# Graph attention on one core: units of 256 edges in place of 128, packed block numbers, and the additions spread over the loop's step

**Profile.** How to read it: one execution, slowest core, us unless ns; L and a number is a source line. 1 busy time by engine, 2 the same in 40 slices (tenths; PEclk the granted TensorE clock), 3 DMA queues, 4 the chain that set the end, 5 groups by cost and what they waited for, 6 DMA issues and landing times.

```text
span 3343.0 us, 62272 instructions
## 1 busy us (share of the span) xinstructions
PE 2236.1 (67%) x13751; PEld 1529.2 (46%) x13752; DVE 2108.1 (63%) x5544; ACT 1214.7 (36%) x3731; POOL 1583.6 (47%) x1674
## 2 busy tenths in 40 slices
PE   5941113776777777777777777777777777777772
PEld 1321112554555555545555555555555555555451
DVE  7969993665656556565556556555655655565667
ACT  3751101333333333333333333333333333333334
POOL 0000004555555555555555555555555555555550
PEclk9995556899888888888888888888888888888886
DMA  3100002222222222222222222222222222222241
GB/s 89 41 29 0 0 0 63 81 82 83 77 80 82 80 77 78 82 79 78 80 80 78 78 82 78 78 80 78 80 80 78 78 78 80 78 81 81 77 77 42
DMA packets 96067, 234.48 MB, mean 70 GB/s; under 512 B 27889, under 2 KB 40905, under 8 KB 95836
## 3 DMA queue, kind: packets, MB, share of 16 engines
q0 software_dynamic: 79744, 217.75, 23.2%
q1 hardware_dynamic: 16296, 16.43, 1.7%
HBM read 224.41 MB, written 9.66 MB: 70 GB/s over the span
## 4 chain that ended last, share of the span: by engine, by line
DVE 31%; PE 22%; another core or an unknown queue 19%; issue 15%; DVEq 9%; ACT 2%; DMA 1%; ACTq 0%; SPq 0%
DVE sums L1015 8%; PE masked_ps L670 6%; DVE unit_low L981 6%; DVE leaky L964 6%; PE turned_ps L686 4%; DVEq L297 3%; DVE keys_i L852 3%; DVE keys_i L851 3%; PE hidden_ps L599 2%; PE masked_ps L669 2%; DVEq L1015 2%; PE hidden_ps L598 2%; ACT keys_i L526 1%; DVEq L989 1%
## 5 line engine op out<-in xcount | busy, mean ns | idle before, releaser
L407 POOL DMA_INDIRECT rows<-qv_table,index x1660 | 1575.4, 949 | 1218.9 <-issue 510.9
L686 PE MATMUL turned_ps<-rows,keys_i 128*128 128x129 f32 x3320 | 540.8, 312 | 345.3 <-ACT keys_i L538 223.3
L1015 DVE SCALAR_TENSOR_TENSOR sums<-sums,shrink,turned_ps 128x129 f32 x1660 | 580.1, 349 | 303.4 <-DVE sums L1015 69.9
L686 PEld LDWEIGHTS turned_ps<-rows,keys_i 128*128 128x128 f32 x3320 | 464.9, 215 | 661.2 <-DVE sums L1015 488.2
L981 DVE TENSOR_REDUCE unit_low<-masked_ps 128x4 f32<-128x512 f32 x415 | 286.3, 690 | 714.3 <-remote 596.2
L659 PE MATMUL hidden_ps<-onehotT,parts_mem 128*128 128x128 bf16 x4980 | 588.1, 233 | 159.7 <-issue 159.0
L659 PEld LDWEIGHTS hidden_ps<-onehotT,parts_mem 128*128 x4980 | 470.1, 107 | 189.1 <-issue 152.4
L526 ACT ACTIVATE keys_i<-masked_ps,peaks 128x128 f32<-128x128 f32 x1660 | 474.5, 369 | 201.5 <-DVE peaks L989 156.2
L656 PE MATMUL hidden_ps<-identf,rows 128*128 128x128 f32 x1660 | 498.2, 300 | 36.3 <-issue 35.8
L670 PE MATMUL masked_ps<-leaky,w_cols 128*128 128x512 f32 x830 | 513.2, 705 | 0.0
L532 ACT ACTIVATE shrink<-growth 128x4 f32<-128x4 f32 x415 | 85.2, 205 | 1010.7 <-DVE sums L1015 973.7
(11 more groups left out here) (127 smaller groups left out, 1560.5 us busy)
## 6 DMA issues: line engine op xcount, KB each, us to landing
rows<-qv_table,index POOLq DMA_INDIRECT x1660
qv_table<-qv_out SPq DMA_DIRECT2D x49, 128.0 KB, 1.7
out<-x_sb SPq DMA_DIRECT2D x2, 1344.0 KB
recv_mem<-unit_blocks SPq DMA_DIRECT2D x1, 896.0 KB
keys_i<-in_src SPq DMA_DIRECT2D x1, 768.0 KB
keys_i<-in_dst SPq DMA_DIRECT2D x1, 768.0 KB
recv_mem<-in_src SPq DMA_DIRECT2D x1, 604.5 KB
out<-x_sb SPq DMA_DIRECT2D x1, 256.0 KB
```

The costliest lines, as they stand in the source:

```text
L407: g.indirect_dma_start(out=rows[:, j, c, 0:2 * F], out_offset=None, in_=table, in_offset=bass.IndirectOffsetOnAxis(ap=index[:, j, c:c + 1] ...
L686: mm = t.matmul(unit_sums_ps[:, c, :], weights[:, j % 2, c * P:(c + 1) * P], rows[:, j % U, c, F:R], start=True, stop=True)
L1015: v.scalar_tensor_tensor(out=at, in0=at, scalar=shrink[:, j % 2, i:i + 1], in1=unit_sums_ps[:, i, :], op0=ALU.mult, op1=ALU.add).then_inc( ...
```

**Old kernel.**

| | before |
|---|---|
| time, median of 3 runs (lowest to highest) | 3353.02 us (3351.95 to 3353.22) |
| profiled execution: time, span | 3344.7 us, 3343.0 us |
| granted TensorE clock, mean of the span | 0.834 of full speed |
| busy in the span: TensorE matmul, VectorE, GpSimd, ScalarE | 2236.1 us (67%), 2108.1 us (63%), 1583.6 us (47%), 1214.7 us (36%) |
| first gather starts | 514.92 us |
| DMA queue of the gathers | 217.75 MB, 23.2% of 16 engines |

**Computes.**

```python
def reference(x, src, dst, edge_attr_128, W_lin, b_lin, W_att, b_att, w_alpha):
    # N_NODES 6250, F = UNITS = 128; 206250 edges (random pairs both ways, and one loop per node), sorted by dst;
    # edge_attr_128 isn't used by what is computed
    recv, send = src, dst
    n_in, n_out = x[recv], x[send]
    wn_out = n_out @ W_lin + b_lin
    e_ij = leaky_relu_0_2(concat([n_in, n_out], -1) @ W_att + b_att)
    a_ij = (e_ij @ w_alpha)[:, 0]
    a_exp = exp(a_ij - segment_max(a_ij, recv)[recv])
    alpha = a_exp / maximum(segment_sum(a_exp, recv)[recv], 1e-12)
    n_i = segment_sum(alpha[:, None] * wn_out, recv)
    return layernorm(x + elu(n_i))          # mean and variance over the 128 features, eps 1e-5
```

**Patch.** A unit is now 256 edges of one block, two units in a chunk; padding to whole units makes 427 chunks, so 48 more gathers of 128 rows. VectorE packs four block numbers of eight bits into one word (`packed`) ahead of the loop, and `blocks_of` loads one word for two chunks and takes the four numbers out by shifts and masks in registers. The sums of a unit are two matmuls that accumulate in PSUM; the first and the second unit of a chunk have semaphores of their own. VectorE's additions are spread between its other operations; the column of ones that sums the weights comes with the table's rows, now 257 elements long, in place of an operation of VectorE in each chunk (`mark_ones`); the operation for the old peak of a new block (`old_peaks`) is replaced by a Relu on ScalarE (`lessen`). The order of the operations in a step of TensorE, VectorE and ScalarE changes too. Declarations of buffers and semaphores are left out of the diff.

```diff
-    PER = 4
+    PER = 2
+    SUB = C // PER
+    EACH = 4 // PER
...
-    table = nc.dram_tensor("qv_table", [NB * P + 1, 2 * F], F32, kind="Internal").ap()
+    table = nc.dram_tensor("qv_table", [NB * P + 1, R], F32, kind="Internal").ap()
...
-        def blocks_of(engine, i, first, n):
-
-            return nc.values_load_multi_w_load_instructions(
-                blocks[:, bass.ds((i * U + first) * PER, n * PER)], engines=(engine,), min_val=0, max_val=NB - 1,
-                skip_runtime_bounds_check_because="they are counts of blocks, clamped to NB - 1")[1]
+        def blocks_of(engine, i, j):
+
+            word = nc.values_load_multi_w_load_instructions(
+                packed[:, bass.ds((i * U + j) // EACH if isinstance(i, int) else i * (U // EACH) + j // EACH, 1)],
+                engines=(engine,), min_val=0, max_val=(1 << 30) - 1,
+                skip_runtime_bounds_check_because="they are four counts of blocks of eight bits, each below 64")[1][0]
+            units = [nc.s_assert_within(word >> 8 * n & 63, 0, NB - 1,
+                                        skip_runtime_bounds_check_because="they are counts of blocks, clamped to NB - 1")
+                     for n in range(EACH * PER)]
+            return [units[at:at + PER] for at in range(0, EACH * PER, PER)]
...
-                        out=rows[:, j, c, 0:2 * F], out_offset=None, in_=table,
-                        in_offset=bass.IndirectOffsetOnAxis(ap=index[:, j, c:c + 1], axis=0),
-                    ).then_inc(gathered[j], 16)
+                        out=rows[:, j % U, c, :], out_offset=None, in_=table,
+                        in_offset=bass.IndirectOffsetOnAxis(ap=index[:, j % U, c:c + 1], axis=0),
+                    ).then_inc(gathered[j % U], 16)
...
+            def lessen(k, j):
+
                 act.wait_ge(growth_ready, k + 1)
-                if past(k, 2):
-                    act.wait_ge(sums_ready, (k - 1) * PER)
-                a.activation(shrink[:, j % 2, :], growth[:, j % 2, :], ACT.Exp).then_inc(shrink_ready, 1)
+                if past(k, 1):
+                    act.wait_ge(shrink_ready, k)
+                a.activation(eased[:], growth[:, j % 4, :], ACT.Relu).then_inc(eased_ready, 1)
+                if past(k, 4):
+                    act.wait_ge(sums_ready, (k - 3) * PER)
+                act.wait_ge(eased_ready, k + 1)
+                a.activation(shrink[:, j % 4, :], eased[:], ACT.Exp, scale=-1.0).then_inc(shrink_ready, 1)
...
                     weigh(k + 2, j + 2)
+                if real(k + 4):
+                    slope(k + 4, j + 4)
                 if real(k + 1):
                     copy_weights(k + 1, j + 1)
-                if real(k + 4):
-                    slope(k + 4, j + 4)
+                if real(k + 2):
+                    lessen(k + 2, j + 2)
...
-                for i in range(PER):
-                    unit = slice(i * UNIT, (i + 1) * UNIT)
-                    t.matmul(whole[:, unit], rows[:, j % U, i, 0:F], identf[:], is_transpose=True,
+                for c in range(C):
+                    unit = slice(c * P, (c + 1) * P)
+                    t.matmul(whole[:, unit], rows[:, j % U, c, 0:F], identf[:], is_transpose=True,
                              start=True, stop=False, skip_group_check=True)
                     for s in range(3):
-                        mm = t.matmul(whole[:, unit], p_parts[:, bass.ds(of[i], 1), s, :].rearrange("p a f -> p (a f)"),
+                        mm = t.matmul(whole[:, unit], p_parts[:, bass.ds(of[c // SUB], 1), s, :].rearrange("p a f -> p (a f)"),
                                       onehotT[:, j % 4, unit], start=False, stop=(s == 2), skip_group_check=True)
...
-            def chunk_sums(k, j):
+            def unit_sums(k, j, first, end, done):
                 pe.wait_ge(weights_ready, k + 1)
-                pe.wait_ge(ones_ready, k + 1)
                 if past(k, 1):
-                    pe.wait_ge(sums_ready, k * PER)
-                for c in range(C):
-                    mm = t.matmul(unit_sums_ps[:, c, :], weights[:, j % 2, c * P:(c + 1) * P],
-                                  rows[:, j % U, c, F:R], start=True, stop=True)
-                mm.then_inc(chunk_sums_done, 1)
-
-            pe.wait_ge(blk_loaded, 32)
+                    pe.wait_ge(sums_ready, (k - 1) * PER + end)
+                for i in range(first, end):
+                    for c in range(i * SUB, (i + 1) * SUB):
+                        mm = t.matmul(unit_sums_ps[:, i, :], weights[:, j % 2, c * P:(c + 1) * P],
+                                      rows[:, j % U, c, F:R], start=(c == i * SUB), stop=(c == (i + 1) * SUB - 1))
+                mm.then_inc(done, 1)
+
+            def low_sums(k, j):
+                unit_sums(k, j, 0, PER // 2, low_sums_done)
+
+            def high_sums(k, j):
+                unit_sums(k, j, PER // 2, PER, high_sums_done)
...
-            def step(i, j, ahead):
+            low_sums(0, 0)
+            held = {}
+
+            def step(i, j):
                 k = i * U + j
-                if real(k + 5):
-                    spread_lanes(i, j + 5)
-                chunk_sums(k, j)
+                if real(k + 4) and j % EACH == 0:
+                    for n, of in enumerate(blocks_of(mybir.EngineType.PE, i, j + 4)):
+                        held[j + n] = of
+                high_sums(k, j)
+                if real(k + 4):
+                    hidden(k + 4, j + 4, i + 1 + (j + 4) // U, held[j])
                 if real(k + 1):
                     turn_weights(k + 1, j + 1)
-                if real(k + 4):
-                    hidden(k + 4, j + 4, i + 1 + (j + 4) // U, ahead)
                 if real(k + 3):
                     mask(k + 3, j + 3)
-
-            chunks(pe, step, lambda i, j: blocks_of(mybir.EngineType.PE, i, j + AHEAD, HALF))
+                if real(k + 1):
+                    low_sums(k + 1, j + 1)
+                if real(k + 6):
+                    spread_lanes(i, j + 6)
+
+            chunks(pe, step)
...
+            v.memset(qv_out[:, :, ONES:R], 1.0).then_inc(filled, 1)
...
+                four = blocks_all[0:1, :].rearrange("a (w n) -> a n w", n=4)
+                v.tensor_copy(packed[:], four[:, 3, :]).then_inc(blk_packed, 1)
+                for n in (2, 1, 0):
+                    dve.wait_ge(blk_packed, 3 - n)
+                    v.scalar_tensor_tensor(out=packed[:], in0=packed[:], scalar=8, in1=four[:, n, :],
+                                           op0=ALU.logical_shift_left, op1=ALU.bitwise_or).then_inc(blk_packed, 1)
...
-            def mark_ones(i, j):
-
-                k = i * U + j
-                row, c = place(i, j)
-                if past(k, U):
-                    dve.wait_ge(chunk_sums_done, k - U + 1)
-                v.tensor_scalar(rows[:, j % U, :, 2 * F], lanes_at[:, bass.ds(row, 1), c:c + C].rearrange("p a c -> p (a c)"),
-                                float(P), None, ALU.is_lt).then_inc(ones_ready, 1)
...
-            def old_peaks(k, j):
+            def grow(k, j):
 
                 dve.wait_ge(new_low_ready, k + 1)
-                if past(k, 1):
-                    dve.wait_ge(growth_ready, k)
-                v.tensor_tensor(old_low[:], peaks[:, bass.ds(k * PER, PER)], fresh[:, bass.ds(k * PER, PER)],
-                                ALU.max).then_inc(old_low_ready, 1)
-
-            def grow(k, j):
-
-                dve.wait_ge(old_low_ready, k + 1)
-                if past(k, 2):
-                    dve.wait_ge(shrink_ready, k - 1)
-                v.tensor_tensor(growth[:, j % 2, :], peaks[:, bass.ds(k * PER + 1, PER)], old_low[:],
+                if past(k, 4):
+                    dve.wait_ge(shrink_ready, k - 3)
+                v.tensor_tensor(growth[:, j % 4, :], peaks[:, bass.ds(k * PER, PER)], peaks[:, bass.ds(k * PER + 1, PER)],
                                 ALU.subtract).then_inc(growth_ready, 1)
 
             def add_sums(k, j, i, of):
 
-                dve.wait_ge(chunk_sums_done, k + 1)
-                dve.wait_ge(shrink_ready, k + 1)
+                if i == 0:
+                    dve.wait_ge(shrink_ready, k + 1)
+                    dve.wait_ge(low_sums_done, k + 1)
+                if i == PER // 2:
+                    dve.wait_ge(high_sums_done, k + 1)
                 if past(k, 1) or i:
                     dve.wait_ge(sums_ready, k * PER + i)
                 at = sums[:, bass.ds(of[i], 1), :].rearrange("p a f -> p (a f)")
-                v.scalar_tensor_tensor(out=at, in0=at, scalar=shrink[:, j % 2, i:i + 1], in1=unit_sums_ps[:, i, :],
+                v.scalar_tensor_tensor(out=at, in0=at, scalar=shrink[:, j % 4, i:i + 1], in1=unit_sums_ps[:, i, :],
                                        op0=ALU.mult, op1=ALU.add).then_inc(sums_ready, 1)
...
-            def step(i, j, of):
+            held = {}
+
+            def step(i, j):
                 k = i * U + j
                 if real(k + 2):
                     lowest(k + 2, j + 2)
```

(91 more changed lines are left out.)

**Forecast.** Block-number loads were taken to bound the old loop, gathers the new one: 427 chunks at 5.48 us (floor 5.03, exposed 0.45) make 2340 us. Replacing the old loop, 3353 - 2743 + 2340 = 2950 us, range 2800 to 3150.

**Effect.** The edit cost 17.8% of the run time.

| | before | after |
|---|---|---|
| time, median (lowest to highest, runs) | 3349.81 us (3343.07 to 3354.61, 10) | 3940.12 us (3931.26 to 3963.31, 9) |
| ratio after / before, 95% interval | | 1.1777 (1.1753 to 1.18) |
| profiled execution: time, span | 3344.7 us, 3343.0 us | 3942.0 us, 3940.2 us |
| granted TensorE clock, mean of the span | 0.834 | 0.79 |
| busy in the span: TensorE matmul, VectorE, GpSimd | 2236.1, 2108.1, 1583.6 us | 2314.7, 1742.9, 1624.6 us |

What follows compares the result with a forecast made beforehand.

Steps and rivals of the forecast that it cites:

- The step that failed: In the chunk loop: every fourth chunk pays about 5.1 us extra for loading sixteen block numbers (line 297) and an unnamed queue.
- Packing the block numbers: In the chunk loop: one packed word for two chunks leaves an estimated 1.5 to 2.5 us of the 5.1 us.
- The floor of the gathers: In the new loop: gathers bind at 1.26 us each, 5.03 us a chunk, 2147 us for 427 chunks.
- exposed pauses: In the new loop: loads, fetches on TensorE and queues' pauses that stay exposed, put at 0.45 us a chunk.
- The stated way to a slower result: In the loop: the pause is fetching the unrolled body and stays; 12 more chunks at 6.61 us, 3432 us; slower 0.04.

**Why the prediction was wrong.**

The forecast was 2950 us (2800 to 3150) for a kernel that took 3940 us: it missed the direction.

**The main cause.** While a stream of gathers is under way, TensorE's semaphore updates (the counts by which it tells the other engines that a result is there) are held until about when the last gather has landed, and ScalarE and VectorE stand. In the changed kernel 672 of 2202 updates in the loop came more than 0.5 us after their matmul's end; with the gathers left out, none of 2325. The changed kernel has such a hold of about 6 us in every second chunk, and its new order lets GpSimd, which is now the slowest engine, run dry during and after it. With the gathers left out the changed kernel takes 2241 us and the kernel before 2665 us; with them 3940 and 3350 us. So the gathers cost 1700 us in the one and 685 us in the other, and a gain of 425 us became a loss of 590 us.

**The step that failed** is that every fourth chunk pays about 5.1 us extra for the load of sixteen block numbers, most of which packing would take away. This was read from the chain of waits, where a load (1.10 us) stands just in front of 3.69 us on an unnamed queue. The two only stood side by side. Without gathers a load of sixteen numbers lengthens its chunk by about 1.5 us (6.16 us against 4.66) and nothing stands behind it. The unnamed queue was TensorE's held update: the matmuls that VectorE waited for there had ended at 2015.74 us, and their update came at 2020.51. It stands there as "remote" or as an unnamed queue because an update that comes so long after its matmul (here 4.8 us) is no longer put to it. The signs were in the trace before. The chain has a pause of 6.04 us on the same queue at 2000.25 us with no load in front, and a load at 2122.52 us with no pause behind it; only 38 of VectorE's 107 waits of more than 2.5 us for these matmuls (600 to 3200 us) stand by a load. And ScalarE, which loads no block numbers, stood through the same pause until 2020.48 us for the hidden layer, though the matmuls for it had ended at 2014.67, and the last gather had been issued by 2018.90.

**Packing the block numbers** did what it could: a load of one word takes 0.30 us in place of 1.10. There was at most 1.5 us per four chunks to win, about 155 us in all, not 5.1 us.

**The floor of the gathers (427 x 5.03 = 2147 us for the loop)** was right as a floor. Without gathers the changed loop takes 3.88 us a chunk, so the floor lies above the engines' own pace: it would take back 427 x (5.03 - 3.88) = 491 us of their work (an estimate; no run shows it alone). But nothing runs at it: a chunk takes 7.69 us. The prediction left 0.45 us a chunk for exposed pauses, without a row for it; the measured distance from the floor is 2.66 us.

**What the order costs, which the prediction did not price.** ScalarE now scales the hidden layer of a later chunk ahead of its copy of the weights, and TensorE makes that hidden layer ahead of the turned weights. When the hidden layer's update is held, the copy stands behind it, the sums behind the copy, and the row buffers that the sums free behind those. GpSimd, whose buffers hold eight chunks, runs out of free ones after eight gathers; when the hold ends, copy and sums must still run before the next gather can start. The cycle of two chunks can be read off: eight gathers take 9.7 us (2015.13 to 2024.83), the rest lands in 1.7, and 4.6 more pass before the next gather starts at 2031.16: 16.0 us, 8.0 a chunk. With the two swaps undone the changed kernel took 3488 us, 453 us less; GpSimd then stood 3.5 us after eight gathers in place of 6.3. The two swaps put alone into the kernel before cost 386 us (3739 us). So the order makes up two thirds to three quarters of the loss of 590 us.

**What the 1700 us are made of.** About 491 us are the floor, by the estimate above; 453 us the order, as measured; the other 756 us, by subtraction, are what stays in either order: holds, landings, and TensorE's lower clock, which no run separates. The kernel before has 685 us of these. Its engines need 5.0 us a chunk on their own, as long as four gathers take, so it had no floor to lose to. With the order undone, the changed kernel comes to 3488 us: the 425 us that its engines save are less than the floor takes by that estimate, and it is still 4% slower than the kernel before.

**The stated way to a slower result** was the fetching of the unrolled body, with 3432 us. It doesn't hold either: the DMA queues of kind "instruction" have no packet between 668 and 3270 us in the kernel before, and none between 691 and 3861 us in the changed one. Without gathers the body is as long, and TensorE is busy for 99% of a stretch of 400 us.

**The clock** follows the holds: it is at 1.00 when the gathers, and the holds with them, are gone. After a hold TensorE restarts at a granted clock of 0.50 (1.2 GHz), so matmuls for the sums take 352 ns on average, against 280 ns in the run without gathers, at 1.00 through the loop. What the lower clock alone costs was not measured.

**What to carry to other kernels.**

A pause that the chain puts on an unnamed queue belongs to whatever ends it: look at what all standing engines wait for, at what stops at that moment (here the landings), and whether the pause also comes without that instruction, before it is given to the instruction that happens to stand in front. Where a result may come late, put the copies that free buffers ahead of the operation that waits for it: in-order engines pass the delay on to all that stands behind. An engine that is made faster than the transfers leaves the transfers without a break; take the kernel's time without the transfers first, to see what there is to win.

**What the runs showed of the hardware that was not expected.**

TensorE's semaphore updates came 6 to 7 us after the end of their matmuls while indirect gathers were landing, and then 0.05 us apart, about when the last gather had landed. VectorE's updates still came through in the same stretch (one at 2020.91 us, between TensorE's matmul end at 2020.20 and its update at 2026.53). Gathers of 128 bytes a row hold the updates as gathers of 1028 bytes do (3908 and 3940 us), so it isn't the bytes. When GpSimd waited for each chunk's landing, the late updates mostly came 0.73 us before the last landing update and 1.09 us after the last gather's instruction (medians). Whether the hold comes from GpSimd's issue of a gather, its descriptors, or the updates of its landing is open; that was not tried.

TensorE itself can stand in such a stretch. In the kernel before, four of its matmuls of the hidden layer (L659, L656) started at 2003.27, 2004.67, 2005.39 and 2006.10 us, 0.7 us or more apart and waiting for nothing that the profile shows; at 2006.24 us the held updates came, and the next matmuls started 0.06 to 0.12 us apart. The Trainium skill (page "SBUF — State Buffer", section "Who interferes with whom") says, of the access to SBUF, that TensorE and ScalarE wait on nobody and that a DMA never contends with a compute engine. The trace agrees for the changed kernel's matmuls, which started at their full pace until 2021.12 us, in the middle of a stream of gathers; whether access to SBUF has a part in the standing of the kernel before or in the held updates, no run here shows.
